# Attention: the maximum tiles of the next step end at unit 26 instead of 28, and their rows are turned in unit 27 instead of 29

### Which function is being tuned?

```python
q = _split(lora_linear(x, Wq, bq, Bq, Aq))
k = _split(lora_linear(x, Wk, bk, Bk, Ak))
v = _split(lora_linear(x, Wv, bv, Bv, Av))
scores = jnp.einsum('bhqd,bhkd->bhqk', q, k) * SCALE
attn = jax.nn.softmax(scores, axis=-1)
out = jnp.einsum('bhqk,bhkd->bhqd', attn, v)
...
return lora_linear(out, Wo, bo, Bo, Ao)
...
x = _layernorm(x + _L1_attn_ref(x, ...), axis=-1)
```

### Which lines change?

`M_END` goes from 28 to 26 and `R_UNIT` from 29 to 27. All else follows from these two: with the same first units, 32 maximum tiles go into two units fewer, so that more of the odd units take two; the rows are turned, scaled, split and sent in unit 27; and the plan of the fill pieces is made anew with these loads and with a limit at unit 26 instead of 28.

```diff
-    M_FIRST, M_END = (3, 4, 5, 4), 28
-    R_UNIT = 29
+    M_FIRST, M_END = (3, 4, 5, 4), 26
+    R_UNIT = 27
```

### What does the profiler show before the change?

One profiled execution on the slowest core, in us unless ns is written; L12 is line 12 of the kernel. 1 busy time (PEld: TensorE's weight loads), 2 busy tenths in 40 slices (PEclk: granted clock), 3 DMA queues, 4 the chain that ended last, 5 costly groups with the idle time before them and its releaser, 6 DMA issues. The chain is left out here.

```text
span 2965.3 us, 36519 instructions
## 1 busy us (share of the span) xinstructions
PE 2655.6 (90%) x13043; PEld 1266.8 (43%) x13043; DVE 1585.5 (53%) x2104; ACT 1130.7 (38%) x1832; POOL 955.3 (32%) x544
## 2 busy tenths in 40 slices
PE   7989986999999665999999999999999877999998
PEld 6867763555655431232332323232333223444443
DVE  4777673544448355566566655666566513344343
ACT  2322221222222121576555664566555551222221
POOL 0000000000000010777765676667766680000000
PEclk9999988999999867999999999999999998999999
DMA  4122316100002211122112120222101203000100
GB/s 153 68 104 99 118 59 244 32 29 29 28 33 83 77 57 62 38 71 64 51 43 79 44 93 24 72 72 72 44 24 51 71 1 115 29 29 29 57 29 29
DMA packets 107680, 185.55 MB, mean 63 GB/s; under 512 B 11776, under 2 KB 28288, under 8 KB 107520
## 3 DMA queue, kind: packets, MB, share of 16 engines
q1 hardware_dynamic: 101856, 177.64, 18.2%
q10 hardware_dynamic: 5664, 5.84, 0.6%
HBM read 113.86 MB, written 69.34 MB: 62 GB/s over the span
## 5 line engine op out<-in xcount | busy, mean ns | idle before, releaser
L1687 ACT ACTIVATE att_probs<-att_score_ps,att_exp_scale 128x512 f32<-128x512 f32 x1024 | 645.5, 685 | 480.7 <-PE att_score_ps L1947 469.0
L1785 DVE TENSOR_REDUCE att_row_max<-att_max_ps 128x1 f32<-128x1024 f32 x512 | 608.2, 1218 | 312.4 <-PE att_max_ps L1930 311.2
L1587 POOL TENSOR_TENSOR att_prob_sums<-att_prob_sums,att_probs 128x1024 f32<-128x1024 f32 x256 | 598.7, 2354 | 51.5 <-ACT att_probs L1687 50.8
L1947 PE MATMUL att_score_ps<-att_queries,att_keys 98*128 98x512 f16 x1024 | 327.3, 388 | 58.2 <-ACT att_probs L1687 41.1
L1930 PE MATMUL att_max_ps<-att_keys,att_queries 96*128 96x512 f16 x1024 | 302.2, 385 | 44.7 <-DMA att_keys<-att_key_rows 21.2
L892 POOL TENSOR_TENSOR ffn_var_eps<-ffn_moments,ffn_eps 128x4 f32<-128x4 f32 x16 | 3.2, 199 | 1017.0 <-DVE ffn_moments L997 1017.0
L1960 PE MATMUL att_mix_ps<-att_probs,att_v 128*32 128x512 f32 x2048 | 271.1, 613 | 2.1 <-DVE att_z L1817 2.0
L1947 PEld LDWEIGHTS att_score_ps<-att_queries,att_keys 98*128 98x128 f16 x1024 | 80.8, 97 | 386.5 <-ACT att_probs L1687 238.5
L1583 POOL TENSOR_TENSOR att_prob_sums<-att_probs 128x1024 f32<-128x1024 f32 x64 | 149.9, 2357 | 260.5 <-ACT att_probs L1687 260.5
L925 ACT ACTIVATE ffn_gated<-ffn_gate_ps,gate_scale 128x512 f32<-128x512 f32 x96 | 66.2, 690 | 380.8 <-PE ffn_up_ps L1081 377.8
L1030 DVE TENSOR_TENSOR ffn_hidden<-ffn_up_ps,ffn_gated 128x512 f32<-128x512 f32 x88 | 60.7, 690 | 258.8 <-ACT ffn_gated L925 258.8
(11 more groups left out here) (208 smaller groups left out, 4617.3 us busy)
## 6 DMA issues: line engine op xcount, KB each, us to landing
ffn_x_tok<-after_stage SPq DMA_DIRECT2D x16, 1024.0 KB, 7.4
att_x_tok<-after_stage SPq DMA_DIRECT2D x16, 1024.0 KB, 8.7
att_queries<-att_query_rows SPq DMA_DIRECT2D x32, 384.0 KB, 4.9
att_keys<-att_key_rows SPq DMA_DIRECT2D x32, 384.0 KB, 5.9
ternary_raw<-in_L_ffn_w SPq DMA_DIRECT2D x3, 2816.0 KB, 18.7
ret_x_t<-in_L_attn_x_T SPq DMA_DIRECT2D x8, 1024.0 KB, 7.9
ret_x_tok<-in_L_attn_x SPq DMA_DIRECT2D x8, 1024.0 KB, 5.4
after_stage<-ret_total SPq DMA_DIRECT2D x8, 1024.0 KB, 4.2
```

Source lines behind the costliest of these rows:

```text
L1587: nc.gpsimd.tensor_tensor(sums, sums, probs[:, kt % RING, heads], ALU.add).then_inc(pooled, 1)
L1687: nc.scalar.activation(probs[:, kt % RING, PAIR * pair + i], score_ps[:, i], ACT.Exp, scale=exp_scale[:, 0:1]).then_inc(exp_made, 1)
L1785: nc.vector.tensor_reduce(row_max[:, t:t + 1], max_ps[:, t % 2], AX.XY, ALU.max, negate=True).then_inc(maxed, 1)
L1947: nc.tensor.matmul(score_ps[:, i], keys[:, g % 2, j, kt * P:(kt + 1) * P], queries[:, g % 2, j, half * CHUNK:(half + 1) * CHUNK], start=Tr ...
```

### How long did it take before?

| | before |
|---|---|
| median of 3 runs | 2972.46 us (2968.52 to 2974.08) |
| profiled execution, its own time | 2967.14 us |
| its span in the profile | 2965.3 us |
| mean granted TensorE clock | 0.957 |
| TensorE busy | 2655.6 us (90%) |
| VectorE busy | 1585.5 us (53%) |
| ScalarE busy | 1130.7 us (38%) |
| GpSimd busy | 955.3 us (32%) |

### Faster or slower?

Run time stayed within half a per cent, up by 0.35%.

| | before | after |
|---|---|---|
| median | 2972.39 us (8 executions) | 2982.68 us (8 executions, 2976.62 to 2990.78) |
| ratio | | 1.0035, 95% interval 1.002 to 1.0049 |
| profiled execution, its own time | 2967.14 us | 2990.78 us |
| its span in the profile | 2965.3 us | 2989.0 us |
| mean granted TensorE clock | 0.957 | 0.948 |

What follows compares the result with a forecast made beforehand. The tensor engine was taken to bound nearly every unit in attention. The terms -4.8 + 4 + 2 + 2 gave about +3 us: 2975 us, no change by the 0.2% bound, with strongest ways to 2956 and 2985 us.

Steps and rivals of the forecast that it cites:

- strongest way to a slower kernel: Attention: more clock falls in the longer tails with little tensor work, for 2985 us; no chance was given.
- -4.8 us for the rows' wait: Attention, start of each step: two units of lead should remove TensorE's wait for the maximum rows everywhere, -4.8 us.
- +4 for the moved tiles: Groups 1 and 2, eight steps: unit 27's tile, hidden by waits for exponentials, is paid in full units, 0.5 us each.
- +2 for later row maxima: Attention: denser maximum tiles make the row maxima lag more, a quarter more of 8.8 us, +2 us.
- +2 for the clock: Step tails grow from about three thin units to five; one or two more clock falls cost about +2 us.
- faster way: Attention: replanned projections and outputs fill stalls of units 27 to 30; a third of 37.7 us goes with 4.8, 2956 us.
- Groups 0 and 3, forecast as free: Attention steps of groups 0 and 3: projections, values or output tiles can fill the emptied units, so nothing is lost.

### Why was the prediction right within 8 us and too low on the clock?

The prediction was 2975 us, "no change" by its bound of 0.2%; measured were 2982.68 us, 0.35% more than before, between the forecast and the 2985 us of its strongest way to a slower kernel. So "no change" missed narrowly, and the sign of its sum held: -4.8 us for the rows' wait, +4 for the moved tiles, +2 for later row maxima and +2 for the clock, about +3 us. One term was far too small, the clock's. (For its faster way, 2956 us, its own terms give 2955; nothing hangs on it.)

**The main cause: the granted clock of TensorE falls in the tails of groups 1 and 2.** A tail is the stretch from the first score of unit 27 to the end of a step. In these two groups, and in the first step of group 0, no projections, values or outputs fill the units behind the last maximum tile. The turn of the rows makes ScalarE late (in the tail of group 1 of the third sequence its next exponential starts 1.91 us behind the turn), and TensorE stalls: in these two groups for 1.27 to 1.44 us with the turn in unit 29, and for 1.27 to 1.68 us with it in unit 27. In the profile before, two of the eight tails fell to 1.2 GHz; in the one after, seven did. A tail of group 1 without a fall took 9.10 us and that of another sequence with one 10.30 us.

The test was to put matmuls whose results nobody reads ("dummies") into the stalls of these eight tails, eight in each. No tail fell in the profile, and the changed kernel took 2972.03 us, a ratio to the kernel before of 1.0007 (0.9996 to 1.0018) against 1.0035 (1.002 to 1.0049) without them: 0.28%, about 8.3 of the 10.3 us. Dummies in the stalls of the kernel before gave 0.9994 (0.9985 to 1.0003), about 1.8 us, so that some 6.5 us are what the change itself brought through the clock. The mean granted clock says the same of all executions and not of the profiled ones alone: on average 0.954 before (26 executions), 0.950 after (8), and 0.956 with the dummies (12).

The prediction had named this and put +2 us on it. Its error was to count "one or two more such falls" from two tails, one with a fall and one without, where the change makes the same thin tail in all eight steps; five more tails fell in the profile. It needs both halves of the change: with the tiles moved and the turn left in unit 29, the low clock in these tails was 9.6 us, in three of eight, against 6.8 us before and 37.6 us after. Why the stall is followed by a fall more often in unit 27 was not shown.

In the two profiles attention spent 50.7 us more at 1.2 GHz and grew by 19.9 us. They overstate the difference: the profiled clocks are 0.957 and 0.948, where the averages are 0.954 and 0.950. The Trainium skill, "TensorE: Matmul & The Clock Gate", Terms, counts as the cost throttled time times one minus the granted share, here half. By that rule 50.7 us would cost 25.4 us (an estimate), and the 37.6 us in the tails 18.8 us (an estimate); the tails took only 13.6 us longer without the dummies than with them. In the tail with a fall TensorE still waits for ScalarE's exponentials (0.43 us) right behind slow matmuls, so part of the low clock seems only to fill such waits. The Trainium skill, the same page, "A second HAM failure mode: psum-queue depth-cycling", tells of another kernel whose clock goes up and down because TensorE idles briefly and often between groups of matmuls. This trace agrees only in part: the idle times are short, but each fall in a tail comes behind one stall of 1.27 to 1.68 us and not behind a long row of them.

**The wait for the rows, forecast -4.8 us: right in the trace, uncertain in the time.** The wait at the start of the steps went from 11.2 to 5.9 us over the whole attention, and what is left is the first step's, whose rows the change does not touch:

```profile
PE att_score_ps L1947 <- DMA att_queries<-att_max_rows: 11.2, 8, 5.8
```

```profile
PE att_score_ps L1947 <- DMA att_queries<-att_max_rows: 5.9, 1, 5.9
```

With dummies in the stalls of both, the kernel with the tiles moved and the turn in unit 27 has a ratio of 1.0007 (0.9996 to 1.0018), and the one with the tiles moved and the turn left in unit 29 has 1.0019 (1.001 to 1.0028): the earlier turn is worth about 3.6 us, but the two intervals overlap. A part came back as another wait. The keys for the next maximum tiles are read from a copy that the step before has stored, and the queue that reads them waits until that copy has landed (7.7 us in the step shown, before and after), not only for the start of the step. So the read does not come sooner with the step: it was issued 9.38 us behind the step's first score before and 9.67 us after, and took up to 6.4 and 7.5 us to land. TensorE's waits from the timelines of the same step of group 2, before and after:

```profile
1980.76 0.60 PE L1947 MATMUL att_score_ps<-att_queries,att_keys 98*128 98x512 f16 x2 [1.00 <-DMA att_queries<-att_max_rows]
...
1995.05 0.60 PE L1930 MATMUL att_max_ps<-att_keys,att_queries 96*128 96x512 f16 x2 [0.65 <-DMA att_keys<-att_key_rows]
```

```profile
2005.70 0.60 PE L1930 MATMUL att_max_ps<-att_keys,att_queries 96*128 96x512 f16 x2 [1.79 <-DMA att_keys<-att_key_rows]
...
2007.81 1.06 PE L1947 MATMUL att_score_ps<-att_queries,att_keys 98*128 98x512 f16 x2
```

Here 1.00 us was saved at the start, and 1.14 us more was waited some 15 us later. The clock fell behind this longer wait too: the two scores that follow take 1.06 us instead of 0.60. In the profiles the wait for keys was followed by a fall in three steps of group 2 after the change and in one before, 6.8 us more at 1.2 GHz; with dummies in the tails the same three steps fell again.

**The moved tiles (+4 us) and the late row maxima (+2 us): about the size forecast.** With the tiles sooner, the turn left in unit 29 and dummies in the stalls, the kernel had a ratio of 1.0019 (1.001 to 1.0028), about 5.6 us, or 7.4 us against the kernel before with dummies of its own. This holds both terms and the plan of the fill pieces made anew. The waits on row maxima alone grew by more than forecast (9.2 to 14.6 us, and 2.8 us at the turn); how the time divides between tiles, plan and waits was not measured.

**Groups 0 and 3, forecast as free: right.** Changed alone they gave a ratio of 0.9995 (0.9985 to 1.0006), while groups 1 and 2 alone gave the whole 1.0035 (1.0023 to 1.0046).

So the loss reads, from the ratios: about +5.6 us for the tiles sooner, -3.6 us for the turn sooner, +8.3 us for the clock in the tails, +10.3 us in all. Counted from the kernel before with dummies the first is +7.4 us and the last +6.5 us. Each is a difference of ratios with intervals of about 0.1% on either side, so they are sizes and not exact figures: the 8.3 us lie clear of zero, the 6.5 us only narrowly, and whether the clock or the tiles cost more is not settled. Two things stay open. How often a tail falls in other executions is known only through their mean clocks. And with groups 1 and 2 changed alone the whole loss came with a mean clock of 0.953 (9 executions), only 0.001 below the kernel before, where the full change lost 0.004: there less of the loss can be the clock. In its profile the waits on row maxima are 14.1 us instead of 9.2, but no run tests whether these are the rest.

### What carries over to other kernels?

Work that is hidden under another engine's pace can still do something: here it kept TensorE busy, and taking it out of a thin stretch, with a stall moved there, cost more through the clock (about 6.5 to 8.3 us) than the shorter wait gave back (about 3.6 us). Before moving matmuls ahead, count in how many places the emptied stretch recurs, read the granted clock in the window of each, and give a stall there something to run. Averages of the granted clock over many executions tell whether two profiles are typical. A wait that is removed at the start of a step should be followed to the next transfer that the step needs: what that transfer waits for may not have moved.

### What did the hardware show that was not expected?

Adding 64 matmuls whose results nobody reads made the changed kernel about 8 us quicker (ratio 1.0007 instead of 1.0035), since they run inside stalls and the granted clock stays at 2.4 GHz. And a stall as short as 1.27 us was followed by a fall to 1.2 GHz where the units around it held little else (group 2 of the first sequence, after the change; the eight weighing matmuls take 1.94 us instead of 1.06):

```profile
1397.54 0.39 PE L1947 MATMUL att_score_ps<-att_queries,att_keys 98*128 98x512 f16 x1 [1.27 <-ACT att_probs L1687]
...
1401.93 1.94 PE L1960 MATMUL att_mix_ps<-att_probs,att_v 128*32 128x512 f32 x8
```

In the kernel before, of the eight tails of groups 1 and 2, the four with stalls of 1.27 us did not fall, and of the four with 1.44 us two did. So the length of the stall alone does not tell whether the clock falls.
